# The last batch of a Mamba block with a mixture of experts: routed tiles through DRAM against all eight experts from SBUF

### Which function is being tuned?

```python
scores = jax.nn.softmax(xf @ gate_w.T, axis=-1)          # 8 experts
_, idx = jax.lax.top_k(scores, 2)
cw = zeros.at[arange(N)[:, None], idx].add(weights)      # 0 for the six others
g = jnp.einsum('nd,efd->nef', xf, wg)
u = jnp.einsum('nd,efd->nef', xf, wu)
y = jnp.einsum('nef,edf->ned', jax.nn.silu(g) * u, wd)
routed = jnp.einsum('ned,ne->nd', y, cw)
shared = jax.nn.silu(xf @ sg.T) * (xf @ su.T) @ sd.T
x = _layernorm(x + routed + shared)
```

### What was edited?

For batch 31 the kernel makes no slots. VectorE forms its eight weights per token (`pr`, 0 for the six experts not chosen), the weights of all eight experts are loaded to SBUF buffers that are free after batch 30's stages, and each expert is applied to all 512 tokens in the transposed copy `mT`. Two pairs of PSUM banks take turns; each expert's result is multiplied by its column of `pr` and added into `xt`, which holds the sum with the shared expert. Batch 31 is then normalized and stored from there. Its scatter, padding, tile loads, tile stores, its load and store of `shared` and its gathers are left out. The tables are the same but for the strand `last`.

```diff
@@ SyncE, last
+                for e in range(NE):
+                    yield NB - 1
+                    if e == 0:
+                        sp.wait_ge(s_scan, (NB - 1) * STEPS)
+                        sp.wait_ge(s_out_mm, (NB - 1) * 2)
+                        sp.wait_ge(s_kept, (NB - 2) * 16)
+                    sp.dma_start(w_dense[e], a["experts"][e]).then_inc(s_w_dense, 16)
@@ GpSimd, post: no scatter; finish: no gather
+                    if b == NB - 1:
+                        continue
-                        for c in range(2):
+                        for c in range(2 if f < NB - 1 else 0):
@@ ScalarE, last
+                for e in range(NE):
+                    yield NB - 1
+                    act.wait_ge(s_up_d, e + 1)
+                    act.activation(hs[e][:], ps_dense[e % 2][0][:], ACT.Tanh, scale=0.5).then_inc(s_tanh_d, 1)
@@ ScalarE, finish
+                        y = fx if f < NB - 1 else y_dense
...
+                            if f == NB - 1:
+                                act.wait_ge(s_summed, (NE - 1) * NTB + t + 1)
@@ TensorE, last
+                for s in range(NE + 1):
+                    if s < NE:
+                        w = w_dense[s]
                         yield NB - 1
+                        if s == 0:
+                            pe.wait_ge(s_scan, NB * STEPS)
+                            pe.wait_ge(*weighs(NB - 1, NS - 1, NTB - 1))
+                            pe.wait_ge(s_x2T, NB * KD)
+                            pe.wait_ge(s_w_dense, NE * 16)
+                        if s >= 2:
+                            pe.wait_ge(s_summed, (s - 1) * NTB)
+                        for o in range(2):
+                            for k in range(KD):
+                                i = pe.matmul(ps_dense[s % 2][o][:], w[:, (2 * k + o) * P:(2 * k + o + 1) * P],
+                                              mT[:, k, :], start=(k == 0), stop=(k == KD - 1))
+                        i.then_inc(s_up_d, 1)
+                    if s:
+                        yield NB - 1
+                        pe.wait_ge(s_hidden_d, s)
+                        for t in range(NTB):
+                            i = pe.matmul(ps_dense[(s - 1) % 2][t // 2][:, t % 2 * D:(t % 2 + 1) * D],
+                                          hs[s - 1][:, t * P:(t + 1) * P], w_dense[s - 1][:, KD * 2 * P:WIDE],
+                                          start=True, stop=True)
+                        i.then_inc(s_down_d, 1)
@@ VectorE, post
+                    if b == NB - 1:
+                        yield b
+                        dve.tensor_tensor(key[:], one1[:], xs[:, :, D:ROW].broadcast_to([P, NTB, NE]), ALU.mult).then_inc(
+                            s_combined, 1)
+                        dve.tensor_tensor(eq[:], one2[:], wide(top2), ALU.mult).then_inc(s_combined, 1)
+                        dve.wait_ge(s_combined, 2)
+                        dve.tensor_tensor(pr[:], key[:], eq[:], ALU.add).then_inc(s_combined, 1)
@@ VectorE, last
+                for s in range(NE + 1):
+                    if s < NE:
+                        gate, up = ps_dense[s % 2]
+                        yield NB - 1
+                        dve.wait_ge(s_tanh_d, s + 1)
+                        dve.scalar_tensor_tensor(out=hs[s][:], in0=hs[s][:], scalar=1.0, in1=gate[:], op0=ALU.add,
+                                                 op1=ALU.mult).then_inc(s_silu_d, 1)
+                        dve.wait_ge(s_silu_d, s + 1)
+                        dve.tensor_tensor(hs[s][:], hs[s][:], up[:], ALU.mult).then_inc(s_hidden_d, 1)
+                    if s:
+                        e = s - 1
+                        yield NB - 1
...
+                        dve.wait_ge(s_down_d, e + 1)
+                        for t in range(NTB):
+                            if e:
+                                dve.wait_ge(s_summed, (e - 1) * NTB + t + 1)
+                            dve.scalar_tensor_tensor(out=y_dense[:, t, :], in0=ps_dense[e % 2][t // 2][:, t % 2 * D:(t % 2 + 1) * D],
+                                                     scalar=pr[:, t, e:e + 1], in1=y_dense[:, t, :], op0=ALU.mult,
+                                                     op1=ALU.add).then_inc(s_summed, 1)
```

More of the change, by code:

```diff
@@ L27 @@
         197.07, 197.07, 197.07, 197.5, 199.33, 199.33, 199.68, 199.97, 200.99, 201.87],
-    "ACT_last": [138.84, 138.84, 138.84, 138.84, 138.84, 138.84, 138.84, 138.84, 138.84, 138.84, 151.12, 151.12,
-        151.12, 151.12, 151.12, 151.12, 151.12, 151.12, 151.12, 151.12, 151.23, 151.23, 151.23, 151.23, 154.03,
-        154.33, 155.54, 167.73, 167.73, 167.73, 168.93, 177.5],
+    "ACT_last": [106.5, 109, 117, 119.4, 121.8, 124.2, 126.6, 129],
     "ACT_post": [55.78, 60.79, 64.51, 67.98, 68.64, 81.05, 82.05, 82.05, 82.21, 82.21, 82.48, 82.48, 82.48, 84.37,
@@ L39 @@
         16.11, 16.11, 18.96, 18.96, 22.51, 22.86, 22.98, 26.72, 26.82, 27.87, 29.41, 29.41, 29.71, 30.7, 30.7, 31.34,
[3 rows of a table removed]
[3 rows of a table added]
     "ACT_weigh": [8.48, 9.88, 9.96, 11.37, 35.44, 35.55, 36.98, 38],
     "DVE_experts": [126.39, 127.67, 135.15, 139.92, 143.23, 145.38, 149.38, 153.59, 160.43, 163.74, 168.71, 174.39],
-    "DVE_last": [112.53, 152.95, 164.57, 184.84, 230.36, 311.57, 358.63, 449.7],
+    "DVE_last": [108, 109.5, 113.4, 114.6, 115.8, 117, 118.2, 119.4, 120.6, 121.8, 123, 124.2, 125.4, 126.6, 127.8,
+        129],
     "DVE_meta": [105.46, 105.54, 106.22, 107.18],
-    "DVE_post": [71.02, 72.55, 73.74, 73.74, 93.47, 93.47, 98.19, 98.83, 98.94, 102.61, 103.24, 103.8, 104.17,
-        104.17, 104.46, 104.65, 104.65, 104.69, 105, 107.57],
+    "DVE_post": [71.02, 72.55, 73.74, 73.74, 93.47, 93.47, 98.19, 98.83, 98.94, 102.61, 103.24, 103.8, 104.17, 104.17,
+        104.46, 104.65, 104.65, 104.69, 105, 107.57],
     "DVE_pre": [-26.77, -26.72, -26.72, -24.69, -24.69, -23.95, -22.76, -22.41, -22.41, -19.64, -19.64, -19.34],
     "DVE_scan": [5, 5.25, 7.1, 7.48, 7.48, 7.48, 7.48, 9.53, 9.53, 10.46, 14.77, 14.77, 16.23, 16.23, 16.38, 17.38,
[4 rows of a table removed]
[4 rows of a table added]
     "DVE_weigh": [12.74, 16.01, 16.01, 16.62, 18.98, 19.32, 19.32, 19.32, 19.32, 20.66, 20.66, 24.9, 24.92, 24.92,
@@ L61 @@
     "PE_inputs": [121.04, 125.23, 135.21, 138.64, 140.17, 144.4, 148.28, 151.52, 159.55, 163.18, 167.51, 171.07],
-    "PE_last": [148.08, 167.62, 219.7, 227.37, 247.27, 247.27, 247.27, 249.58, 249.58, 249.58, 249.58, 249.58,
-        249.75, 257.63, 258.8, 266.24, 266.33, 440.81, 440.81, 440.81, 488.05, 488.05, 488.05, 505.59],
+    "PE_last": [106, 107, 110, 111.2, 112.4, 113.6, 114.8, 116, 117.2, 118.4, 119.6, 120.8, 122, 123.2, 124.4, 125.6],
     "PE_post": [53.16, 53.4, 54.4, 56.66, 59.91, 60.49, 60.62, 61.48, 71.33, 72.34, 73.66, 74.64, 75.5, 75.82, 76.36,
         78.25, 80.39, 80.87, 81.19, 82.18, 85.81, 85.81, 86.11, 86.33, 86.52, 86.6, 87.44, 87.94, 88.1, 88.19, 89.15,
-        89.51, 89.51, 92.3, 92.51, 97.91, 98.52, 99.16, 100.51, 100.86, 102.64, 103.7, 103.82, 105.46, 105.71,
-        106.08, 106.08, 109.46],
+        89.51, 89.51, 92.3, 92.51, 97.91, 98.52, 99.16, 100.51, 100.86, 102.64, 103.7, 103.82, 105.46, 105.71, 106.08,
+        106.08, 109.46],
     "PE_pre": [-33.55, -32.2, -29.99, -29.08, -25.16, -24.89, -23.09, -22.89, -20.13, -19.22, -15.7, -15.7, -15.25,
@@ L80 @@
     "POOL_pre": [-86.49, -48.02, 1.43, 4.33],
-    "POOL_scan": [3.16, 7.44, 8.02, 8.02, 10.17, 10.17, 10.17, 13.32, 17.38, 17.38, 22.44, 23.36, 29.05, 29.05,
-        29.05, 29.05, 29.1, 30.36, 30.68, 30.68, 34.41, 34.41, 36.55, 37.96, 41.51, 46.78, 47.9, 48.04, 60.78, 60.78,
-        61.58, 61.58],
+    "POOL_scan": [3.16, 7.44, 8.02, 8.02, 10.17, 10.17, 10.17, 13.32, 17.38, 17.38, 22.44, 23.36, 29.05, 29.05, 29.05,
+        29.05, 29.1, 30.36, 30.68, 30.68, 34.41, 34.41, 36.55, 37.96, 41.51, 46.78, 47.9, 48.04, 60.78, 60.78, 61.58,
+        61.58],
     "SP_B_rows": [-8.39],
@@ L92 @@
     "SP_inputs": [-73.28],
-    "SP_last": [126.5, 126.5, 126.5, 133.39, 133.79, 133.79, 135.75, 135.75, 136.01, 145.95, 145.95, 151.51, 157.76,
-        164.79, 174.05, 174.05, 174.05, 177.57, 177.57, 177.59, 177.59, 191.9, 195.38, 210.31],
+    "SP_last": [60, 60.2, 60.4, 60.6, 60.8, 61, 61.2, 61.4],
     "SP_results": [134.1, 138.04, 141.64, 152.33, 155.61, 158.1, 162.71, 167.17, 167.17, 174.78, 190.01, 195.25],
@@ L177, in build @@
         ended, finished = ended + take, finished + done
-    P0, NLAST = pairs_to[NG - 2], tiles[NG - 1] // 2
     group_of_pair = [g for g in range(NG) for _ in range(tiles[g] // 2)]
@@ L273, in build, with halves @@
         ws_d = w_shared[:, KD * 2 * P:WIDE]
[L276 to L288, removed]
+        o = NB % 2
+        def halves(v):
+            v = v[:].rearrange("p a d -> p (a d)")
+            return [v[:, i * T * CT // 2:i * T * CT // 2 + WIDE] for i in range(2)]
+        w_dense = [*halves(dt[o]), *halves(dtx[o]), *halves(xc[o])]
+        w_dense += [v[:].rearrange("p a d -> p (a d)")[:, 0:WIDE] for v in (xnT[o], xt[NB % NX_IN])]
```

(102 more changed lines are left out.)

### What does the profiler show before the change?

How to read it: one execution, slowest core, us unless ns; L and a number is a source line. 1 busy time by engine, 2 the same in 40 slices (tenths; PEclk the granted TensorE clock), 3 DMA queues, 4 the chain that set the end, 5 groups by cost and what they waited for, 6 DMA issues and landing times. The chain is left out here.

```text
span 5199.1 us, 75855 instructions
## 1 busy us (share of the span) xinstructions
PE 4223.6 (81%) x20928; PEld 2947.1 (57%) x20928; DVE 4324.5 (83%) x6184; ACT 3540.4 (68%) x6433; POOL 3579.7 (69%) x2252
## 2 busy tenths in 40 slices
PE   3778788788888888888888888888888888888872
PEld 2455555565565566555565555566555666656662
DVE  4899989988888898888888888888888888888841
ACT  4666666677666667767677767667777777777743
POOL 4666666666665667766677777677777786778854
PEclk6889989999898999888899999899998999999986
DMA  2122322443333323332333432333344443555555
GB/s 96 60 66 94 104 84 83 115 129 123 100 117 115 115 71 109 106 97 87 94 92 90 112 97 95 91 95 86 102 113 126 124 126 103 143 148 155 163 155 156
DMA packets 357156, 563.53 MB, mean 108 GB/s; under 512 B 40433, under 2 KB 203378, under 8 KB 356610
## 3 DMA queue, kind: packets, MB, share of 16 engines
q1 hardware_dynamic: 286082, 457.85, 28.7%
q0 software_dynamic: 49152, 67.27, 6.5%
q10 hardware_dynamic: 21504, 33.56, 1.7%
HBM read 440.66 MB, written 186.05 MB: 121 GB/s over the span
## 5 line engine op out<-in xcount | busy, mean ns | idle before, releaser
L600 POOL TENSOR_TENSOR dBx<-dtx,Bbc 128x1024 f32<-128x1024 f32 x1024 | 2430.2, 2420 | 726.8 <-DVE hs L1231 711.0
L1231 DVE TENSOR_TENSOR_SCAN hs<-ps,dBx 128x512 f32<-128x512 f32 x2048 | 2402.2, 1208 | 214.9 <-ACT ps L755 103.9
L755 ACT ACTIVATE ps<-dt,A 128x512 f32<-128x512 f32 x2048 | 1392.4, 689 | 589.1 <-DVE hs L1231 560.5
L977 PE MATMUL ps<-ident,hs 128*128 128x128 f32 x8192 | 1341.3, 303 | 492.1 <-DVE acc L1247 386.8
L977 PEld LDWEIGHTS ps<-ident,hs 128*128 128x128 f32 x8192 | 1038.0, 155 | 967.5 <-DVE acc L1247 611.7
L1247 DVE SCALAR_TENSOR_TENSOR acc<-ps,C_tok,acc 128x512 f32<-128x512 f32 x1792 | 1277.8, 739 | 270.0 <-PE ps L977 250.9
L657 POOL DMA_INDIRECT fx<-Y_slots,slots x256 | 406.4, 1587 | 115.4 <-issue 57.3
L633 POOL DMA_INDIRECT X_slots<-xs,slots x256 | 254.3, 993 | 262.8 <-DVE slots L1358 195.5
L1133 PE MATMUL ps<-xsT,wx 128*128 128x128 f32 x2432 | 324.2, 286 | 24.9 <-ACT xsT L845 24.9
L1220 DVE SCALAR_TENSOR_TENSOR xc<-ps,conv_w,xc 128x511 f32<-128x511 f32 (+2 forms) x384 | 286.2, 746 | 56.6 <-ACT xc L719 45.6
L1133 PEld LDWEIGHTS ps<-xsT,wx 128*128 128x128 f32 x2432 | 305.1, 200 | 42.8 <-issue 41.3
(11 more groups left out here) (210 smaller groups left out, 5999.7 us busy)
## 6 DMA issues: line engine op xcount, KB each, us to landing
Bbc<-B_scratch SPq DMA_DIRECT2D x512, 256.0 KB, 3.5
wx<-in_experts SPq DMA_DIRECT2D x308, 384.0 KB, 3.9
Y_slots<-zeros SPq DMA_DIRECT2D x228, 256.0 KB, 4.4
xin<-X_slots SPq DMA_DIRECT2D x308, 128.5 KB, 3.0
Y_slots<-xin SPq DMA_DIRECT2D x308, 128.0 KB, 1.9
xt<-in_x SPq DMA_DIRECT2D x32, 512.0 KB, 3.9
shared<-xt ACTq DMA_DIRECT2D x32, 512.0 KB, 2.6
fx<-shared SPq DMA_DIRECT2D x32, 512.0 KB, 3.7
```

Of the source, the lines that this page charges most:

```text
L600: pool.tensor_tensor(dBx[u % 3][:], dtx[b % 2][:, 2 * h:2 * h + 2, :], Bbc[g % NBB][:, n % CH:n % CH + 1, :].broadcast_to([P, 2, T]), ALU. ...
L755: act.activation(psA[s % 2][:], dt[b % 2][:, j, :], ACT.Exp, scale=A[:, j, n:n + 1]).then_inc(s_dA, 1)
L977: i = pe.transpose(psH[w % 2][:, j * P:(j + 1) * P], hs[(n * CT + j) % NHB][:, t * P:(t + 1) * P], ident[:])
L1231: dve.tensor_tensor_scan(hs[s % NHB][:], psA[s % 2][:], dBx[s // 2 % 3][:, s % 2, :], 0.0, ALU.mult, ALU.add).then_inc(s_scan, 1)
```

### What were the times without the change?

| | |
|---|---|
| median of 3 runs | 5199.52 us (5192.5 to 5209.96) |
| span of the profiled execution | 5199.1 us |
| busy share, PE / DVE / ACT / POOL | 81% / 83% / 68% / 69% |
| 5060 to 5200 us, busy PE | 45.1 of 140 us |
| 5060 to 5200 us, busy POOL | 58.3 of 140 us |
| issues of expert weights, 384 KB each | median 4.2 us to landing (into wx), 6.3 (into dt) |

### Faster or slower?

The edit hardly moved the run time (-0.26%).

The changed kernel takes 5177.16 us (median of 7 runs, 5172.06 to 5185.9). The kernel before, run beside it, takes 5192.5 us (7 runs, 5183.51 to 5209.96). The ratio is 0.9974, 95% interval 0.9964 to 0.9985: 0.26% faster, about 13.5 us. The forecast was a gain of 31 us, from 5199 us.

What follows compares the result with a forecast made beforehand. Bound by its tail, the last batches' outputs passing singly through fx: 5157.8 plus an estimated 2 and 9.9 us gives 5169.7; less traffic (4 to 8 off) and the loop (4 to 9 back) nearly cancel; 5168 us, range 5154 to 5187.

Steps and rivals of the forecast that it cites:

- Batch 31 out of the row of finishes: Tail: batch 31 leaves the row through fx; after batch 30's norm (5157.8) remain an estimated 2 us plus 9.9.
- Less traffic beside the gathers: Gathers of batches 29 and 30: less traffic beside them may take off 4 to 8 us.
- The loop ahead of batch 29's sums: ScalarE's order: the eighth tanh, near 5116, stands ahead of batch 29's sums, ready near 5107; 4 to 9 us come back.
- The early weights: Eight weight loads of 384 KB, beside batch 31's own stages, may cost a few us.
- The strongest way to slower: Dense steps stall in fixed order, or early weights delay batch 31; finishes start 40 us later, end near 5215; slower 0.05.

### Why the prediction held its range but was wrong about the size

The changed kernel was forecast at 5168 us, in a range of 5154 to 5187, with a chance of 0.84 for a gain over 0.3%. It took 5177.16 us; the ratio of 0.9974 (interval 0.9964 to 0.9985) is a gain of 0.26%, about 13.5 us, less than half of the 31 us forecast, and most likely under the 0.3% that was called likely. That the time lies in the range is partly luck: the forecast counted from 5199 us, and the kernel before took 5192.5 us beside the changed one. The same gain from 5199.5 us would be 5186, at the very top of the range.

**Main cause.** In the kernel before, the last batches are finished one behind the other (gathers, four sums, norm, store). Taking batch 31 out of that row saved 29.1 us, and its dense loop took 21.5 us back: ScalarE issues in one fixed order, and the eight tanh steps of the loop stand ahead of batch 29's sums. In the profile the last packet of batch 29's gathers ended at 5108.08 us, and its sums start at 5129.79 us, as the eighth tanh ends; in between no DMA packet ran. From the first gather to the end of the sums (`less_fin`) it was 42.4 us. With three of the tanh steps put behind batch 29's finish, and nothing else changed, it was 20.8 us, and the kernel took 5162.08 us (ratio 0.9931 to the kernel before, interval 0.9915 to 0.9948). With two of eight experts left out of the loop, the stretch from the load of fx to the end of the sums was 14.8 us shorter, two turns of the loop, and the kernel took 5164.97 us. The Trainium skill says, in "PSUM — Partial Sum Buffer", section "Engine vs sequencer instructions", that ScalarE's queue is strict FIFO. The traces agree: ScalarE was idle 6.80 us before the eighth tanh while batch 29's sums, whose input was there, did not start.

**Batch 31 out of the row of finishes: right.** The forecast was that behind batch 30's norm remain only batch 31's sums, squares, norm and store, and that 29.4 us go. The step from batch 30's `less_fin` to batch 31's fell from 37.92 to 8.85 us, 29.1 less. That the row runs through the buffer fx alone was not quite so: in the kernel before, batch 31's first gather, at 5168.41, was released by the last expert pair's store to `Y_slots`. It came 6.1 us after the issue of its load of fx, where batch 30's came 3.7 us after.

**Less traffic beside the gathers: right, about 7.9 us; and a term that was not forecast, 2.7 us.** 4 to 8 us of traffic were forecast. From batch 29's first gather to its `less_fin` it was 26.4 us before and 20.8 with the tanh steps out of the way, 5.5 us less; beside its gathers the kernel before moved 243 GB/s, the changed one 48. The step from batch 29's `less_fin` to batch 30's fell by 5.1 us, from 38.94 to 33.85, and not all of that is traffic. In the kernel before, the last packet of batch 30's gathers ended at 5146.51, and ScalarE began the sums at 5149.51, behind a step of the last routed pairs (L883) in its order:

```profile
5149.14 0.47 ACT L883 ACTIVATE xnT<-ps,xnT 128x256 f32<-128x256 f32 x1 [1.48 <-PE ps L1186]
5149.51 0.41 ACT L898 ACTIVATE fx<-fx 128x256 f32<-128x256 f32 x1
```

In the changed kernel that packet ended at 5163.32, and the sums began at 5163.63:

```profile
5163.63 0.42 ACT L856 ACTIVATE fx<-fx 128x256 f32<-128x256 f32 x1 [25.51 <-DMA fx<-Y_slots,slots]
```

So 3.0 us of waiting became 0.3: about 2.7 us of the 5.1 were ScalarE's fixed order, which the change cleared for batch 30 as it blocked it for batch 29, and about 2.4 us were faster store, load and gathers.

**The loop ahead of batch 29's sums: the right mechanism, sized at 4 to 9 us, measured 21.5.** This is the step that failed. The eighth tanh was expected near 5116 us, with a loop begun near 5073, and began at 5129.30. (Seven turns of the 6.5 us that the forecast took would already reach beyond 5118; 5116 comes out if the first two experts, which use the two pairs of banks, overlap and five turns follow the third tanh. The trace shows that: the first two tanh steps are 2.0 us apart.) About 6.2 us of the 13.3 are these five turns: the sum took four matmuls at 0.61 us for one. The mean in a row is that of a record, and each call of a float32 matmul of 512 columns has two (256 calls in the code, x512 in the row for the MLP's matmuls). The four calls are eight records and take 3.70 us, so a turn is 7.40 us, and one of the five after the third tanh was 9.10, where the granted clock was 0.68. The other 7.1 us are the start: the first up matmuls ended at 5074.11, but the first tanh stood behind half of batch 28's norm until 5080.94. And the forecast set the start of a tanh against 5112, which is the end of the sums in the kernel before; they had started at 5110.57.

**The early weights: named, left out of the sum, 5.0 us.** The forecast said they may cost a few us and counted none. Counted from the start of batch 31's last pair of back-to-back scan steps, which lies at 4980.24 us in the kernel before and at 4977.87 in the changed one, its norm in front of the experts (`xs`) came after 75.2 us in the kernel before, after 80.2 in the changed one, and after 75.2 with one load of weights in place of eight. Batch 29's load of fx came 6.3 us later from that step than in the kernel before: 5.0 us up to the norm, by the weights, and 1.3 behind it. With the first dense matmuls put behind the last routed pair, and not ahead of it, this second part was gone (26.1 us from the norm to the load of fx, as before, and not 27.4). Its first gather came 5.6 us later: about 0.7 us came back, since no scatter of batch 31 stands ahead of it any more. (By the clock of the span it is 3.2 us, as this execution had been 2.4 us ahead at the scan step.) That the end would come 5.0 us earlier without the weights is not shown: the one run with one load lost 3.3 us of them again behind the norm of `xs`, where TensorE ran at a granted clock of 0.50, and its first gather came only 1.5 us earlier than in the changed kernel.

The terms, from that scan step on: + 5.6 (first gather later) + 21.5 (tanh steps ahead of batch 29's sums) - 5.5 (batch 29's traffic) - 5.1 (batch 30's traffic and order) - 29.1 (the row) = - 12.6 us, and the two ends, 5184.2 - 4977.87 and 5199.1 - 4980.24, differ by 12.5.

**The strongest way to slower** that was named is a stall by the fixed order or by the early weights that costs 40 us. Both stalls were there, about 27 us together, and did not outweigh the gain.

The place of the first dense matmuls ahead of the last routed pair is no rival to the main cause: with them behind it the pair's result came 1.5 us earlier (3.0 against a run with the same granted clock, 0.78 to 0.79, in that stretch), but batch 29's sums still started behind the eighth tanh, 24.8 us after the gathers' last packet, and the kernel took 5182.9 us in its one run.

### What carries over to other kernels?

When work is taken off a serial row and put beside it, look where its steps stand in the order of every engine that the row still uses: here eight steps of 0.6 us that wait for TensorE held what stands behind them for 21.5 us, the time of the loop and not their own. Put such steps behind the row's next work, as late as their result allows; here three table entries took the ratio to the kernel before from 0.9974 to 0.9931, which is 22 us, and the two medians, taken at different times, differ by 15 us. Before a row's mean is multiplied by calls in the code, compare its count with the calls. And a load that is issued early was not free here: eight loads ahead of a pair's tokens in SyncE's order put off the last scan step and what follows, by 5.0 us at batch 31's norm, though their data was wanted 100 us later. Whether the order or the shared bandwidth did it was not separated.

### What did the runs show of the hardware?

A float32 matmul of 128x128 on 512 columns is two records of 0.605 us mean that overlap; four calls took 3.70 us at a granted clock of 1.00. The clock was not steady in the loop, though TensorE did the same in every turn, eight up records and eight down records, with 1.97 us of idle ahead of the next up matmuls. Two turns of the changed kernel, from the table of stretches (PE busy, granted clock, DMA share, GB/s):

```profile
5101.50:5105.30 3.80, 3.64 (x9) 1.00 0.50 71
5109.00:5114.40 5.40, 5.34 (x9) 0.68 0.00 0
```

At 0.68 (part of the stretch at 1.2 GHz, the rest at 2.4) the same eight records took 5.40 us instead of 3.70, so one such turn costs 1.7 us. The changed kernel had one in the loop, the kernels with one load and with the swapped matmuls two. Ahead of the loop it differed as well: the 8 us behind batch 31's norm had 1.00 in the changed kernel, 0.78 to 0.79 in two of the others and down to 0.50 in a third. Differences of 2 to 3 us between the ends of single executions are therefore not read as effects here.
